# Two transformer layers on eight cores: expert weights spread to the partitions through DRAM, expert rows re-tiled, the last gate and up tile in one product group

**Profile.** The page is one execution under the profiler, slowest core; times in us unless marked ns, Lnnn a source line. Parts: engine busy times, 40 slices in busy tenths (PEclk is TensorE's granted clock), DMA queues, the critical chain, the costliest instruction groups (busy, mean ns, idle before and its releaser), DMA issues.

```text
span 225.0 us, 4647 instructions; the slowest of 8 cores (222.3 to 225.0 us)
## 1 busy us (share of the span) xinstructions
PE 194.8 (87%) x1734; PEld 168.7 (75%) x1734; DVE 162.8 (72%) x314; ACT 134.1 (60%) x226; POOL 96.6 (43%) x98
## 2 busy tenths in 40 slices
PE   2646088898999999984999898999999999999993
...
DVE  1389999999999996367379967789346967442583
ACT  0699975998997569922426663456652455284340
POOL 5106005410421246675516498976572317325140
PEclk9988569999999999997699999999999999999998
DMA  4940356503651133895100565200453300000011
...
## 3 DMA queue, kind: packets, MB, share of 16 engines
...
q0 software_dynamic: 160, 0.36, 0.7%
...
## 4 chain that ended last, share of the span: by engine, by line
PE 43%; DVE 34%; issue 7%; SPq 7%; DMA 3%; ACT 2%; POOL 1%; DVEq 0%; POOLq 0%; ACTq 0%
DVE values L851 15%; SPq L486 6%; PE gu L539 5%; PE gu L540 5%; PE gu L541 5%; DVE mx L956 4%; PE acc L539 3%; DMA stk<-split 3%; PE acc L541 3%; PE acc L540 3%; DVE xn L909 2%; PE pv L656 2%; DVE mx L955 2%; DVE bits L843 2%; PE paira L630 1%
## 5 line engine op out<-in xcount | busy, mean ns | idle before, releaser
L851 DVE COPY_PREDICATED values<-bits,values 128x1024 f32<-128x1024 uint16 (+1 forms) x28 | 38.4, 1404 | 4.2 <-ACT values L747 3.6
L1034 POOL TENSOR_TENSOR hs<-hb,hs 128x256 fp32r<-128x256 f32 (+1 forms) x18 | 15.4, 858 | 44.5 <-ACT hs L827 44.5
L539 PE MATMUL gu<-xT,wG 128*128 128x256 f32 x112 | 32.9, 294 | 0.1
L540 PE MATMUL gu<-xT,wG 128*128 128x256 f32 x112 | 31.6, 282 | 0.0
L541 PE MATMUL gu<-xT,wG 128*128 128x256 f32 x112 | 31.5, 282 | 0.0
L818 ACT ACTIVATE th<-gu 128x256 f32<-128x256 f32 (+1 forms) x40 | 15.0, 381 | 16.4 <-PE gu L541 16.3
L827 ACT CAST hs<-hb 128x256 fp32r<-128x256 f32 (+1 forms) x40 | 15.9, 404 | 14.9 <-POOL hb L1062 11.7
L1062 POOL TENSOR_TENSOR hb<-hb,combB 128x256 f32<-128x256 f32 x22 | 16.7, 762 | 17.3 <-DVE hb L994 13.8
L539 PEld LDWEIGHTS gu<-xT,wG 128*128 128x128 f32 x112 | 21.1, 188 | 1.7 <-DVE hb L994 0.7
L987 DVE SCALAR_TENSOR_TENSOR th<-th,gu 128x256 f32<-128x256 f32 (+1 forms) x40 | 16.5, 414 | 7.0 <-ACT th L818 6.8
L541 PEld LDWEIGHTS gu<-xT,wG 128*128 128x128 f32 x112 | 21.1, 189 | 0.0
...
## 6 DMA issues: line engine op xcount, KB each, us to landing
...
```

Of the source, the lines that this page charges most:

```text
L539: pe.matmul(out, lhs(0), rhs(0), start=start, stop=False, **more)
L540: pe.matmul(out, lhs(0), rhs(1), start=False, stop=False, **more)
L851: dve.copy_predicated(value_of(r, kept), bit_of(r, bit), value_of(r, other)).then_inc(select_done, 1)
L1034: pool.tensor_tensor(hs[rows, g % 3, 1, :], hb[rows, g % 2, :], hs[rows, g % 3, 0, :].bitcast(F32), ALU.subtract).then_inc(h_lo["pool"], 1)
```

**Starting point.**

| | us |
|---|---|
| median of 3 executions (lowest to highest) | 228.26 (226.72 to 238.07) |
| the profiled execution: its own time | 226.76 |
| the profiled execution: span of the slowest core | 225.0 |
| spans of the eight cores | 222.3 to 225.0 |
| TensorE busy | 194.8 (87%) |
| VectorE busy | 162.8 (72%) |
| ScalarE busy | 134.1 (60%) |
| GpSimd busy | 96.6 (43%) |

**Reference program.**

```python
def reference(x, ...):                          # x: (16, 256, 256)
    xn = layernorm(x)
    x = x + attn0(xn) + ffn0(xn)                # 16 heads of 16, causal
    xn = layernorm(x)
    x = x + attn1(xn) + moe1(xn)                # rotary attention
    return x

def ffn0(x):                                    # weights are looked up: lut has 16 values
    gate, up = x @ lut[gate_idx].T, x @ lut[up_idx].T        # 688 rows each
    return (silu(gate) * up) @ lut[down_idx].T

def moe1(x):                                    # 8 experts of 176 rows, the best 2 of a token count
    probs = softmax(x @ gate_w.T)
    topk_p, topk_i = top_k(probs, 2)
    comb = (one_hot(topk_i, 8) * topk_p[..., None]).sum(1)   # token x expert
    h = silu(x @ w1[e].T) * (x @ w2[e].T)       # for every expert e
    y = sum over e of comb[:, e] * (h @ w3[e].T)
    return y + (silu(x @ sw1.T) * (x @ sw2.T)) @ sw3.T       # 352 shared rows
```

**Patch.** The expert rows are laid out so that expert tiles 0 to 7 hold the first 128 rows of one expert each, and tiles 8 to 10 the remaining 48 rows of all eight. The weights of the first eight tiles are then one row of `comb` each: ScalarE copies the eight rows (`comb_rows`), a DMA stores them to DRAM (`KEEP`), and a second one reads them back into all 128 partitions of `combB` (`SPREAD`, 1 MB written). Only tiles 8 to 10 are still spread by products (`CB`, three instead of eleven). In layer 0, gate and up of the last tile (48 rows each) go through one product group of 112 columns, gate at 0 and up at 64. The orders of all engines are new.

```diff
+EREST = EI - P
-N_GU0, N_DN0 = KT * 2 * INTER, T0 * D
+T0_LAST = INTER - (T0 - 1) * P
+UP_AT = 64
+LAST_WIDE = UP_AT + T0_LAST
+N_GU0, N_DN0 = (T0 - 1) * GU_TILE + KT * LAST_WIDE, T0 * D
...
     "sp": """
-        LOAD:gu1_5 LOAD:wo1 LOAD:gu1_6 LOAD:gu1_4 LOAD:dn1_5 STK:2:0 STK:2:1 STK:2:2 STK:2:3 LOAD:dn1_6 NM:2:0
-        LOAD:dn1_4 NM:2:1 STK:3:0 STK:3:1 STK:3:2 NM:3:0 STK:3:3 NM:3:1 OUT:2 OUT:3
+        LOAD:gu1_3 LOAD:wo1 LOAD:dn1_5 LOAD:dn1_2 LOAD:dn1_6 LOAD:dn1_4 LOAD:gu1_6 STK:2:0 KEEP:2 STK:2:1 SPREAD:2
+        STK:2:2 STK:2:3 NM:2:0 NM:2:1 STK:3:0 STK:3:1 STK:3:2 STK:3:3 NM:3:0 KEEP:3 SPREAD:3 NM:3:1 OUT:2 OUT:3
     "pe": """
-        PV:1:1 ST:1:6 ST:1:7 STM:1:6 PV:1:2 STM:1:7 D:0:4 PROJ:0 D:0:5 PV:1:3 TR:1 G:1:4 OT:1 X:2 G:1:5 PROJ:1 QK:2
-        G:2:0 D:1:4 D:1:5 G:2:1 WARM:5 G:2:2 VR:2 G:2:3 D:2:0 G:2:4 CT:2 G:2:5 CB0:2 MAX:2:0 MXM:2:0 D:2:1 X:3
-        MAX:2:1 MXM:2:1 G:2:6 MAX:2:2 MAX:2:3 MXM:2:2 MXM:2:3 D:2:2 D:2:3 CB1:2 MAX:2:4 MXM:2:4 G:2:7 NM:2:0 QK:3
+        ST:1:6 ST:1:7 STM:1:6 PV:1:2 STM:1:7 D:1:3 PROJ:0 D:0:4 D:0:5 PV:1:3 TR:1 G:1:4 OT:1 G:1:5 X:2 PROJ:1 QK:2
+        G:2:0 WARM:3 D:1:4 D:1:5 G:2:1 VR:2 G:2:2 G:2:3 CT:2 D:2:0 X:3 D:2:1 G:2:4 G:2:5 MAX:2:0 MXM:2:0 MAX:2:1
+        MXM:2:1 D:2:2 MAX:2:2 MXM:2:2 MAX:2:3 MXM:2:3 G:2:6 NM:2:0 QK:3 MAX:2:4 MXM:2:4 D:2:3 G:2:7 G:2:8 ST:2:0
...
+        def last_gate_up(h, kt):
+            at = (T0 - 1) * GU_TILE + kt * LAST_WIDE
+            return wA[:, h, at:at + LAST_WIDE]
+
+        def up_of(g, r, j):
+            if r < B and j == T0 - 1:
+                return gu[g % 2][UP_AT:LAST_WIDE, 0, :]
+            return gu[g % 2][:, 1, :]
...
+                elif kind == "KEEP":
+                    sp.wait_ge(comb_rows_done, r - B + 1)
+                    sp.dma_start(comb_kept[r - B], comb_rows).then_inc(comb_in_dram, 16)
+                elif kind == "SPREAD":
+                    sp.wait_ge(comb_in_dram, 16 * (r - B + 1))
+                    sp.wait_ge(qk_lo, 1)
+                    if r > B:
+                        sp.wait_ge(weighted, TE * (r - B))
+                    sp.dma_start(combB[:, 0:NE, :], comb_kept[r - B].partition_broadcast(P)).then_inc(comb_spread, 16)
...
-                    for x, t in enumerate(range(4 * c, min(4 * c + 4, TE))):
+                    for x, t in enumerate(range(NE, TE)):
                         mm = pe.matmul(banks(s)[:, x // 2, (x % 2) * S:(x % 2 + 1) * S], esel(t),
-                                       combT[:, :], start=True, stop=True)
+                                       combT[0:40, :], start=True, stop=True)
...
-                    for half in range(2):
+                    if r < B and j == T0 - 1:
+                        for kt in range(KT):
+                            mm = three(gu[g % 2][0:LAST_WIDE, 0, :], lambda h: last_gate_up(h, kt),
+                                       lambda h: xT[:, r % B, h, kt, :], start=kt == 0, stop=kt == KT - 1)
+                    for half in range(0 if r < B and j == T0 - 1 else 2):
...
-                    act.copy(combT[:, :], banks(s)[0:40, 0, 0:S]).then_inc(comb_hi, 1)
+                    wait(act, comb_in_dram, 16 * (r - B))
+                    act.copy(comb_rows, banks(s)[0:NE, 0, 0:S]).then_inc(comb_rows_done, 1)
+                    act.copy(combT[0:40, :], banks(s)[0:40, 0, 0:S]).then_inc(comb_hi, 1)
...
-                    if (j - TS) % 4 == 0:
-                        unit_read(pool, (f"CB{(j - TS) // 4}", r, None))
+                    if j == TS:
+                        pool.wait_ge(comb_spread, 16 * (r - B + 1))
+                    elif j == TS + NE:
+                        unit_read(pool, ("CB", r, None))
                     pool.tensor_tensor(hb[:, g % 2, :], hb[:, g % 2, :], combB[:, j - TS, :], ALU.mult).then_inc(weighted, 1)
...
+    def by_tile(w):
+        return np.concatenate([w[:, 0:P].reshape(NE * P, D), w[:, P:].reshape(NE * EREST, D)])
```

More of the change, by code:

```diff
@@ L57 @@
 N_QKVR = KT * (3 * D + NE)
-T0_LAST = INTER - (T0 - 1) * P
 DN_COL, GU_HALF = N_GU0, 2 * GU_TILE
@@ L91 @@
 CHUNK_LO_BY = ("pool", "pool", "pool", "pool")
-UNIT_KINDS = ("X", "NM", "QK", "TR", "V", "VR", "OT", "CT", "CB0", "CB1", "CB2", "MAX", "ST", "PROJ")
+UNIT_KINDS = ("X", "NM", "QK", "TR", "V", "VR", "OT", "CT", "CB", "MAX", "ST", "PROJ")
 LAST_READ = {other: n + 1 for n, (_, other, _) in enumerate(SELECTS)}
@@ L105 @@
     "sp": """
-        LOAD:qkv0 LOAD:wo0 STK:0:0 STK:0:1 STK:0:2 STK:0:3 LOAD:qkv1 NM:0:0 NM:0:1 STK:1:0 STK:1:1 STK:1:2 STK:1:3
-        NM:1:0 LOAD:dn1_2 NM:1:1 LOAD:dn1_1 LOAD:dn1_0 LOAD:gu1_0 LOAD:gu1_2 LOAD:gu1_1 LOAD:gu1_3 LOAD:dn1_3
-        LOAD:gu1_5 LOAD:wo1 LOAD:gu1_6 LOAD:gu1_4 LOAD:dn1_5 STK:2:0 STK:2:1 STK:2:2 STK:2:3 LOAD:dn1_6 NM:2:0
-        LOAD:dn1_4 NM:2:1 STK:3:0 STK:3:1 STK:3:2 NM:3:0 STK:3:3 NM:3:1 OUT:2 OUT:3
+        LOAD:qkv0 LOAD:wo0 STK:0:0 STK:0:1 STK:0:2 STK:0:3 NM:0:0 NM:0:1 STK:1:0 STK:1:1 STK:1:2 STK:1:3 LOAD:qkv1
@@ L110 @@
+        NM:1:0 LOAD:dn1_0 NM:1:1 LOAD:gu1_0 LOAD:gu1_1 LOAD:dn1_1 LOAD:gu1_2 LOAD:gu1_5 LOAD:gu1_4 LOAD:dn1_3
+        LOAD:gu1_3 LOAD:wo1 LOAD:dn1_5 LOAD:dn1_2 LOAD:dn1_6 LOAD:dn1_4 LOAD:gu1_6 STK:2:0 KEEP:2 STK:2:1 SPREAD:2
+        STK:2:2 STK:2:3 NM:2:0 NM:2:1 STK:3:0 STK:3:1 STK:3:2 STK:3:3 NM:3:0 KEEP:3 SPREAD:3 NM:3:1 OUT:2 OUT:3
     """,
     "pe": """
-        WARM:10 X:0 WARM:0 WARM:8 WARM:7 WARM:2 WARM:4 QK:0 X:1 V:0 WARM:6 MAX:0:0 MXM:0:0 MAX:0:1 MXM:0:1 MAX:0:2
-        MXM:0:2 MAX:0:3 MXM:0:3 G:0:0 WARM:13 MAX:0:4 MXM:0:4 MAX:0:5 MXM:0:5 WARM:3 MAX:0:6 MXM:0:6 MAX:0:7 MXM:0:7
@@ L114 @@
[L114 to L118, removed]
@@ L119 @@
-        PV:1:1 ST:1:6 ST:1:7 STM:1:6 PV:1:2 STM:1:7 D:0:4 PROJ:0 D:0:5 PV:1:3 TR:1 G:1:4 OT:1 X:2 G:1:5 PROJ:1 QK:2
-        G:2:0 D:1:4 D:1:5 G:2:1 WARM:5 G:2:2 VR:2 G:2:3 D:2:0 G:2:4 CT:2 G:2:5 CB0:2 MAX:2:0 MXM:2:0 D:2:1 X:3
-        MAX:2:1 MXM:2:1 G:2:6 MAX:2:2 MAX:2:3 MXM:2:2 MXM:2:3 D:2:2 D:2:3 CB1:2 MAX:2:4 MXM:2:4 G:2:7 NM:2:0 QK:3
-        G:2:8 D:2:4 D:2:5 ST:2:0 ST:2:1 G:2:9 MAX:2:5 MAX:2:6 MXM:2:5 MXM:2:6 G:2:10 D:2:6 G:2:11 ST:2:2 MAX:2:7
-        MXM:2:7 PV:2:0 CB2:2 NM:2:1 D:2:7 G:2:12 G:2:13 D:2:8 ST:2:3 ST:2:4 G:3:0 ST:2:5 PV:2:1 MAX:3:0 ST:2:6
@@ L124 @@
[L124 to L128, removed]
+        X:0 WARM:10 WARM:5 WARM:8 WARM:6 QK:0 X:1 WARM:7 V:0 WARM:4 WARM:11 MAX:0:0 MAX:0:1 MXM:0:0 WARM:0 MXM:0:1
@@ new lines @@
+        MAX:0:2 MXM:0:2 MAX:0:3 MXM:0:3 MAX:0:4 WARM:13 G:0:0 MXM:0:4 MAX:0:5 MXM:0:5 WARM:2 MAX:0:6 MXM:0:6 MAX:0:7
+        MXM:0:7 NM:0:0 QK:1 NM:0:1 G:0:1 ST:0:0 ST:0:1 STM:0:0 STM:0:1 ST:0:2 STM:0:2 ST:0:3 STM:0:3 PV:0:0 ST:0:4
+        STM:0:4 ST:0:5 STM:0:5 PV:0:1 ST:0:6 STM:0:6 MAX:1:0 MXM:1:0 PV:0:2 MAX:1:1 ST:0:7 STM:0:7 MXM:1:1 G:0:2
+        MAX:1:2 MAX:1:3 MXM:1:2 MXM:1:3 G:0:3 D:0:0 MAX:1:4 MAX:1:5 MXM:1:4 G:1:0 D:0:1 MXM:1:5 NM:1:0 PV:0:3
+        MAX:1:6 MAX:1:7 MXM:1:6 MXM:1:7 D:0:2 G:1:1 V:1 G:1:2 D:0:3 ST:1:0 ST:1:1 STM:1:0 STM:1:1 G:1:3 TR:0 NM:1:1
@@ new lines @@
+        PV:1:0 OT:0 D:1:0 D:1:1 ST:1:2 ST:1:3 STM:1:2 STM:1:3 G:0:4 G:0:5 ST:1:4 ST:1:5 STM:1:4 D:1:2 STM:1:5 PV:1:1
+        ST:1:6 ST:1:7 STM:1:6 PV:1:2 STM:1:7 D:1:3 PROJ:0 D:0:4 D:0:5 PV:1:3 TR:1 G:1:4 OT:1 G:1:5 X:2 PROJ:1 QK:2
+        G:2:0 WARM:3 D:1:4 D:1:5 G:2:1 VR:2 G:2:2 G:2:3 CT:2 D:2:0 X:3 D:2:1 G:2:4 G:2:5 MAX:2:0 MXM:2:0 MAX:2:1
+        MXM:2:1 D:2:2 MAX:2:2 MXM:2:2 MAX:2:3 MXM:2:3 G:2:6 NM:2:0 QK:3 MAX:2:4 MXM:2:4 D:2:3 G:2:7 G:2:8 ST:2:0
+        D:2:4 ST:2:1 MAX:2:5 MXM:2:5 D:2:5 MAX:2:6 MAX:2:7 MXM:2:6 MXM:2:7 G:2:9 D:2:6 CB:2 NM:2:1 PV:2:0 ST:2:2
@@ new lines @@
+        ST:2:3 G:2:10 G:2:11 ST:2:4 ST:2:5 PV:2:1 D:2:7 D:2:8 D:2:9 ST:2:6 MAX:3:0 MXM:3:0 G:2:12 ST:2:7 MAX:3:1
+        MXM:3:1 PV:2:2 MAX:3:2 MAX:3:3 MXM:3:2 MXM:3:3 G:2:13 D:2:10 NM:3:0 PV:2:3 MAX:3:4 MAX:3:5 MXM:3:4 MXM:3:5
+        D:2:11 G:3:0 TR:2 VR:3 G:3:1 ST:3:0 ST:3:1 G:3:2 D:2:12 MAX:3:6 CT:3 MXM:3:6 G:3:3 D:2:13 MAX:3:7 CB:3
+        MXM:3:7 G:3:4 ST:3:2 ST:3:3 PV:3:0 NM:3:1 D:3:0 D:3:1 G:3:5 G:3:6 D:3:2 ST:3:4 ST:3:5 PV:3:1 D:3:3 D:3:4
+        G:3:7 ST:3:6 ST:3:7 PV:3:2 D:3:5 G:3:8 OT:2 PV:3:3 D:3:6 G:3:9 G:3:10 TR:3 G:3:11 PROJ:2 D:3:7 OT:3 G:3:12
@@ L129 @@
+        D:3:8 D:3:9 G:3:13 PROJ:3 D:3:10 D:3:11 D:3:12 D:3:13
     """,
     "act": """
[L131 to L144, removed]
@@ L145 @@
-        H:3:11 G:3:13 H:3:12 OT:3 H:3:13
+        VALUE:0:0 VALUE:0:1 X:0 HI:qkv0 VALUE:0:2 VALUE:0:3 VALUE:0:4 VALUE:0:5 VALUE:0:6 VALUE:0:7 QK:0 VALUE:1:0
+        VALUE:1:1 VALUE:1:2 VALUE:1:3 X:1 VALUE:1:4 VALUE:1:5 VALUE:1:6 VALUE:1:7 V:0 WHI:0 VALUE:2:0 VALUE:2:1
+        VALUE:2:2 WHI:1 VALUE:2:3 VALUE:2:4 VALUE:2:5 VALUE:2:6 NM:0:0 G:0:0 QK:1 NM:0:1 VALUE:2:7 G:0:1 ST:0:0
+        ST:0:1 ST:0:2 ST:0:3 PV:0:0 ST:0:4 ST:0:5 WHI:2 PV:0:1 ST:0:6 VALUE:3:0 VALUE:3:1 ST:0:7 H:0:0 H:0:1 G:0:2
@@ new lines @@
+        VALUE:3:2 PV:0:2 G:0:3 VALUE:3:3 VALUE:3:4 H:0:2 VALUE:3:5 NM:1:0 H:0:3 HI:wo0 G:1:0 VALUE:3:6 VALUE:3:7
+        H:1:0 G:1:1 PV:0:3 V:1 G:1:2 ST:1:0 ST:1:1 G:1:3 H:1:1 WHI:3 OT:0 H:1:2 NM:1:1 PV:1:0 HI:qkv1 ST:1:2 ST:1:3
```

(84 more changed lines are left out.)

12 lines of the change are left out of this document (8 added, 4 removed).

**Outcome.** Faster: a run takes 2.8% less time than it did.

The changed kernel takes 221.32 us and the kernel before 227.8 us, each the median of four executions. One execution of each (230.31 and 238.07 us), in which some cores ran longer at a lower granted clock, is left out of the ratio, and such executions are left out of all that follows. The rest took 220.72 to 221.37 us and 226.72 to 228.26 us: ratio 0.9722, 95% interval 0.9664 to 0.9781, that is 6.3 us. The profiled execution took 220.72 us, with a span of 219.0 us on its slowest core (core 7; before it was core 0).

What follows compares the result with a forecast made beforehand. TensorE was taken to set the pace from 140 us, VectorE's lookup up to about 82 us. From near 227 us, savings of 3.1 to 4.0 us less about 0.5 us given back made 223.8 us, range 220.0 to 228.0.

Steps and rivals of the forecast that it cites:

- 28 products that TensorE no longer does: Whole kernel: 16 spreading products and 12 of the last gate and up tiles leave TensorE, together 3.1 to 4.0 us.
- "Within 2%": Whole kernel: time changes by no more than 2% either way, chance 0.58.
- TensorE is idle for 3 us between the layers and runs at 0.83 of its clock.: Around 100 to 120 us, between the layers: a reading of the profile before, with no term in the sum.
- A product costs 112 ns, so 16 of them are 1.8 us, all on the path.: Stretch from 140 us, bounded by TensorE: 16 of 22 products spreading expert weights go, saving 1.8 us.
- About 0.5 us is given back, at the stacking transfers.: SyncE's queue: store and spread delay the third and fourth stacking groups some 2 us, mostly hidden; about 0.5 us lost.
- an estimate of 5.7: SyncE's queue, per image: the spread's 1.05 MB at 183 GB/s takes 5.7 us.
- the feared way to 232 us: Both images: stacking transfers queue behind the whole spread, TensorE stops 5.7 us twice; over 2% slower had chance 0.11.
- The 12 products of layer 0's last tile are worth 1.3 to 2.2 us.: Before the turn of the layers, partly at lower clock: 12 of 24 gate and up products go, saving 1.3 to 2.2 us.

**Why the prediction was right on the direction and wrong on the cause.**

The main cause: in the kernel before, VectorE's normalization of the first image between the layers was held by GpSimd. One instruction took 3.47 to 3.49 us instead of 0.41 us on seven of eight cores (3.05 us on the other), while GpSimd issued the DMAs for a 0/1 matrix (1.30 us) and subtracted a weight piece (2.37 us). TensorE stood still for 3.0 us (2.7 on that other core), and its granted clock then fell to the lower of its two levels for a while (the stretch up to layer 1's first tile averaged 0.66 on the slowest core, and 1.00 after the change). The new orders issue that DMA 25 us earlier and let the subtraction come later. Moving just these GpSimd steps in the kernel before gives 223.9 us, a ratio of 0.9843 (0.9743 to 0.9943), 3.6 us of the 6.3; in the profiled executions the span of the median core falls by 4.2 us, of 5.9 with the whole change. Putting them back into the changed kernel costs 2.7 us. The rest of the gain is mostly image 1's attention, which ends 1.2 us earlier.

Forecast was 223.8 us, 3.2 us gained, all of it from 28 products that TensorE no longer does; measured were 221.3 us and 6.3 us. That the time still lies within the stated 220 to 228 us is luck: most of it was gained in a place that the sum left out. "Within 2%" had been given the highest chance, 0.58, and over 2% faster 0.31.

- *"TensorE is idle for 3 us between the layers and runs at 0.83 of its clock."* This is the step that failed: it was read and then taken as given, as if the change left it as it was. The sum has no term for this wait and for the clock behind it, and the change took both away: the stretch from image 1's last attention transposes to layer 1's first tile fell from 13.9 to 8.8 us. TensorE's wait in the kernel before names the normalization, and that instruction's longest of eight took 3486 ns where the median was 410:

```profile
PE pairb L686 <- DVE xn L909: 3.0, 1, 3.0
```

- *A product costs 112 ns, so 16 of them are 1.8 us, all on the path.* The price holds: with 16 products put back into the changed kernel, without units or waits, layer 1 takes 1.9 us longer. But the change did not gain it over the kernel before. From layer 1's first tile on, it takes 107.3 us against 106.8 before, as the new order costs more than the products save: with the 16 products put back it takes 109.2 us, 2.4 us more than before. In the changed kernel TensorE's busy time there falls and its idle time rises by about as much. The kernel before (stretch, length, TensorE busy, products):

```profile
113.80:221.40 107.60, 105.76 (x960) 94.11 (x958) 72.43 (x176) 53.66 (x118) 55.50 (x60) 1.00 0.21 38
```

and the changed one:

```profile
107.80:215.60 107.80, 104.28 (x944) 92.27 (x942) 75.49 (x176) 51.12 (x117) 59.68 (x63) 1.00 0.27 62
```

  16 products fewer are 1.5 us of busy time less; idle went from 1.84 to 3.52 us.
- *About 0.5 us is given back, at the stacking transfers.* This term was too small: TensorE's idle time in layer 1 rises by 1.7 us, and not at those transfers. TensorE's waits in layer 1 of the changed kernel:

```profile
PE paira L565 <- DVE xt L1002: 0.9, 1, 0.9
PE pairb L606 <- DVE comb L973: 0.9, 1, 0.9
PE pairb L627 <- DMA stk<-split: 0.8, 1, 0.8
PE paira L627 <- DVE mx L984: 0.3, 1, 0.3
PE acc L565 <- DVE hs L1027: 0.3, 1, 0.3
```

  The wait for image 1's last sum (0.9 us), for the maxima and for the hidden split are new; those for the weights and the stacking were there before (0.8 and 0.9 us). The 1 MB spreads landed in 7.8 and 4.5 us, against an estimate of 5.7, and TensorE did not stop for them: the feared way to 232 us, with stacking transfers queued behind the spread and two stops of 5.7 us, did not open.
- *The 12 products of layer 0's last tile are worth 1.3 to 2.2 us.* Not seen in the change. The new orders with all the old products reach layer 1 at 107.2 us, the changed kernel at 107.3. Alone, on the kernel before, the wide product group gave a ratio of 0.999 (0.985 to 1.013), an interval too wide to exclude 1.3 to 2.2 us; in its trace six of the 12 products are worth 0.7 us at full clock, 0.12 us each.

Open stay two things. The attention of image 1 ends 1.2 us earlier (transposes at 98.5 instead of 99.7 us); the orders do it, as it is 98.0 us with them and the old products, but by which step was not tried. And what the spread through DRAM is worth by itself: in the new orders with all the old products the kernel took 230.2 us, 8.9 us more than the changed one. Of that only some 2 us are the 16 spreading products; the rest are waits at places that I chose for them, with a lower granted clock behind the longest (0.97 over layer 1 on the slowest core).

The Trainium skill, "SBUF — State Buffer", section "Who interferes with whom", has VectorE and GpSimd share one port pair, which a one-source VectorE instruction takes when it runs in a two-port mode, and "Whoever issues first gets the shared pair for the whole instruction; the other fully blocks". The traces agree for the subtraction: with only the DMA moved in the kernel before (224.85 us, ratio 0.9908), the first normalizing instruction started 0.29 us after GpSimd's subtraction, took 2.20 us instead of 0.41, and the pair of them ended 0.48 us after it. No trace shows the port itself or the mode. Read with that rule, the row of 3486 ns gives an estimate of what moving GpSimd's work is worth: 3.1 us for the hold, plus what the clock gives back.
